# Attention 2: groups 4 and 5 score four heads at once on 32-row tiles, and batch 0's follow-up work is issued some steps earlier

**Profile.** The page is one execution under the profiler, slowest core; times in us unless marked ns, Lnnn a source line. Parts: engine busy times, 40 slices in busy tenths (PEclk is TensorE's granted clock), DMA queues, the critical chain, the costliest instruction groups (busy, mean ns, idle before and its releaser), DMA issues. The chain is left out here.

```text
span 328.8 us, 4067 instructions
## 1 busy us (share of the span) xinstructions
PE 292.4 (89%) x1435; PEld 118.1 (36%) x1440; DVE 228.6 (70%) x252; ACT 231.6 (70%) x352; POOL 57.7 (18%) x44
## 2 busy tenths in 40 slices
PE   8789999899977787777799998999999899999995
PEld 2566443334322222222232232332244344344433
DVE  2792287587998888988924013769999999979121
ACT  5357679442478788888876875789997788778552
POOL 9500320035800000000000010415066000100010
PEclk9799799988999999999999999999999999999999
DMA  7930730044041102202000000352022620000001
GB/s 269 419 164 2 257 128 0 0 128 146 16 179 66 47 21 66 66 3 65 4 2 1 2 0 0 115 158 66 0 96 99 191 60 6 0 2 0 0 32 41
DMA packets 10616, 23.98 MB, mean 73 GB/s; under 512 B 1696, under 2 KB 2080, under 8 KB 10080
## 3 DMA queue, kind: packets, MB, share of 16 engines
q1 hardware_dynamic: 10592, 23.66, 20.9%
HBM read 17.50 MB, written 8.13 MB: 78 GB/s over the span
## 5 line engine op out<-in xcount | busy, mean ns | idle before, releaser
L1584 ACT ACTIVATE prob<-ps 128x512 f32<-128x512 f32 x128 | 70.1, 594 | 23.1 <-PE ps L607 20.6
L1088 DVE TENSOR_REDUCE mx<-ps 128x2 f32<-128x1024 f32 x64 | 76.8, 1222 | 12.2 <-PE ps L592 12.1
L1175 DVE TENSOR_TENSOR prob<-prob,bias_k_exp 128x2048 f32<-128x2048 f32 x32 | 74.0, 2344 | 6.1 <-ACT prob L1555 6.1
L1555 ACT ACTIVATE prob<-ps 128x1024 f32<-128x1024 f32 x64 | 63.1, 1024 | 13.8 <-PE ps L640 9.7
L659 PE MATMUL ps<-prob,vx 128*32 128x512 f32 x512 | 68.2, 604 | 0.4 <-DVE prob L1175 0.2
L607 PE MATMUL ps<-qg,kg 32*128 32x512 f32 x112 | 28.0, 489 | 17.4 <-ACT prob L1584 15.3
L640 PE MATMUL ps<-qg,kg 128*128 128x512 f32 (+1 forms) x112 | 36.2, 451 | 2.4 <-ACT prob L1555 1.3
L607 PEld LDWEIGHTS ps<-qg,kg 32*128 32x128 f32 x112 | 11.1, 181 | 51.0 <-ACT prob L1584 38.6
L1690 POOL TENSOR_SCALAR state_b<-state,gate_b 128x512 f32<-128x512 f32 x8 | 12.5, 1572 | 90.4 <-DVE state L998 90.3
L592 PE MATMUL ps<-kg,qg 32*128 32x512 f32 x112 | 28.0, 495 | 0.3
L1724 POOL TENSOR_SCALAR state_b<-state,gate_b 128x512 f32<-128x512 f32 x2 | 7.2, 3606 | 114.8 <-DVE state L998 114.8
(11 more groups left out here) (204 smaller groups left out, 380.8 us busy)
## 6 DMA issues: line engine op xcount, KB each, us to landing
qg<-split_q SPq DMA_DIRECT2D x14, 256.0 KB, 2.7
kg<-split_k SPq DMA_DIRECT2D x56, 64.0 KB, 2.3
weights<-weights_in SPq DMA_DIRECT2D x1, 2116.0 KB, 13.9
weights<-weights_in SPq DMA_DIRECT2D x1, 1536.0 KB, 9.3
bias_k<-bias_by_key SPq DMA_DIRECT2D x1, 1024.0 KB, 17.6
weights<-bias_by_query SPq DMA_DIRECT2D x1, 1024.0 KB, 4.9
split_q<-rows_q SPq DMA_DIRECT2D x2, 512.0 KB, 7.5
split_k<-rows_k SPq DMA_DIRECT2D x2, 512.0 KB, 8.1
```

The source lines that it names most:

```text
L1088: V.tensor_reduce(dst, ps[:, max_bank(p):max_bank(p) + 2, :], AX.X, ALU.max).then_inc(s["a_max"], 1)
L1175: V.tensor_tensor(four, four, bk_exp[:, kt, :].unsqueeze(1).to_broadcast([P, HG, T]), ALU.mult).then_inc(s["dv_biased"], 1)
L1555: A(prob[:, 2 * n % NPROB:2 * n % NPROB + 2, :], score_pair(n), ACT.Exp).then_inc(s["b_exp"], 2)
L1584: A(prob_of(e), ps[:, score_bank(v, e), :], ACT.Exp).then_inc(s["b_exp"], 1)
```

**Old kernel.**

| | before |
|---|---|
| time, median of 3 | 330.49 us (330.37 to 330.54) |
| the profiled execution's own time | 330.6 us |
| span of that execution | 328.8 us |
| PE busy | 292.4 us (89%) |
| DVE busy | 228.6 us (70%) |
| ACT busy | 231.6 us (70%) |
| DVE L1175, bias product of a round | x32, 74.0 us, mean 2344 ns |
| ACT L1555, exponential of a pair | x64, 63.1 us, mean 1024 ns |
| PE L640, score of a head | x112, 36.2 us, mean 451 ns |

**Computes.**

```python
q, k, v = split_heads(h @ qkv_w.T + bias)        # B = 2, H = 16 heads of 8, T = 512
q, k = unit(q) * sm, unit(k)
attn = softmax(einsum('bhqd,bhkd->bhqk', q, k) + attn_bias)
out  = einsum('bhqk,bhkd->bhqd', attn, v)
x = x + (out @ proj_w.T + proj_b) * g1
h = _ln(x) * (s2 + 1.0) + sh2
x = x + (gelu(h @ fc1_w.T + fc1_b) @ fc2_w.T + fc2_b) * g2
```

**Modification.** In groups 4 and 5 each score product reads only its head's own 32 rows of keys and queries, and the four products of a round, on four different row ranges, are issued one after another. The projection of batch 0 goes to bank 7 in place of bank 0 and is issued at e = 89 and 91 (before 99 and 101). Centre, variance and the first MLP product of batch 0 move from e = 115, 121, 133 to 103, 111, 131; the sums of the second pair of groups are turned and spread at e = 79 and 85 (81 and 91). The matching steps of VectorE and ScalarE move with them. Three waits are written out for the new orders: on `o_norm`, on `s_x` and on `b_exp`.

```diff
         def branch_bank(k, b):
-            return {..., (5, 0): 0, (5, 1): 5, ...}.get((k, b), b)
+            return {..., (5, 0): 7, (5, 1): 5, ...}.get((k, b), b)
...
                     def score(e):
-                        rows = slice(0, P) if i >= 2 else slice(SP * j, SP * (j + 1))
-                        keys = kg[i % RING][:, j, :] if i >= 2 else keys_of(i, j)
+                        rows = slice(0, P) if i in (2, 3, 6, 7) else slice(SP * j, SP * (j + 1))
+                        keys = kg[i % RING][:, j, :] if i in (2, 3, 6, 7) else keys_of(i, j)
...
                     def values(n):
                             if v == BOUNDED and i >= 4 and i % 2 == 0:
                                 pe.wait_ge(s["o_norm"], i // 2 - 1)
+                                if i == 6:
+                                    pe.wait_ge(s_x, 11)
...
                         for e in range(1, NE + back - 2, 2):
-                            if e < NE:
+                            if 64 <= e < 96:
+                                if e % 4 == 1:
+                                    for head in range(e - 1, e + 3):
+                                        score(head)
+                            elif e < NE:
                                 score(e - 1)
                                 score(e)
...
-                            if e % 32 == 17 and 0 <= r < NR - 1:
+                            if e in (49, 79, 113):
                                 turn_sums(r)
-                            if e % 32 == 27 and 0 <= r < NR - 1:
+                            if e in (59, 85, 123):
                                 spread(r)
-                            if e == 99:
+                            if e == 89:
+                                pe.wait_ge(s["o_norm"], 2)
                                 project(0, 0)
-                            if e == 101:
+                            if e == 91:
                                 project(0, 1).then_inc(att[a]["proj"], 1)
-                            if e == 115:
+                            if e == 103:
+                                pe.wait_ge(s["b_exp"], 94)
                                 center(7, 0)
-                            if e == 121:
+                            if e == 111:
                                 variance(7, 0)
+                            if e == 131:
+                                mlp_first(3, 0, 0)
                             if e == 133:
-                                mlp_first(3, 0, 0)
                                 mlp_first(3, 0, 1)
...
-                        keep_warm(3, branch_bank(5, 0))
+                        keep_warm(3, variance_bank(7, 0))
...
                         for n in range(NE // HG):          # VectorE
-                            if n >= 8 and n % 8 == 3:
+                            if n in (11, 18, 27):
                                 invert(n // 8 - 1)
-                            if n >= 8 and n % 8 == 5:
+                            if n in (13, 20, 29):
                                 normalise(n // 8 - 1)
-                            if n == 24:
+                            if n == 22:
                                 update(5, 0, att[1]["proj"], 0)
-                            if n == 30:
+                            if n == 27:
                                 norm(7, 0)
...
                         for n in range(NE // 2):           # ScalarE
-                            if n == 57:
+                            if n == 53:
                                 square(7, 0)
-                            if n == 60:
+                            if n == 56:
                                 root(7, 0)
-                            if c == 3 and i >= 3 and i % 2 == 1:
+                            if n in (27, 41, 59):
                                 widen(i // 2 - 1)
```

More of the change, by code:

```diff
@@ L274, in branch_bank @@
         def branch_bank(k, b):
-            return {(3, 0): 3, (3, 1): 3, (4, 0): 2, (4, 1): 0, (5, 0): 0, (5, 1): 5, (6, 0): 4, (6, 1): 5}.get((k, b), b)
+            return {(3, 0): 3, (3, 1): 3, (4, 0): 2, (4, 1): 0, (5, 0): 7, (5, 1): 5, (6, 0): 4, (6, 1): 5}.get((k, b), b)
         def center_bank(n, b):
```

**Estimate beforehand.** TensorE and VectorE run almost level; once TensorE is relieved, VectorE sets the pace. Its 3.8 us of idle time less 0.4 us left standing gives 3.4 us gained: 330.5 - 3.4 = 327.1 us, range 326.2 to 328.9 us.

**Outcome.** New time over old: 0.9924, so faster.

The changed kernel took 327.5 us (median of 7 executions, 326.63 to 329.05) beside 329.3 us for the kernel before (all 7 of its executions, 328.91 to 330.54). The ratio is 0.9924 with a 95% interval of 0.9896 to 0.9953, so the change makes the kernel faster by 2.5 us, between 1.5 and 3.4 us. The two medians alone lie 1.8 us apart, inside that interval. The profiled execution took 326.91 us, its span is 325.1 us.

What follows compares the result with a forecast made beforehand.

Steps and rivals of the forecast that it cites:

- VectorE would set the pace: Groups 4 and 5: VectorE's floor is its last bias product's end, 304.55 us, less 3.8 us of idle time.
- the 5.4 us of TensorE time saved: Eight rounds of groups 4 and 5: 0.68 us less TensorE time each, 5.4 us in all, not all expected as gain.
- VectorE's 3.8 us of idle time: VectorE's waits up to its last bias product, 3.8 us in all; the forecast expected all but 0.4 us to go.
- 0.4 us of VectorE's idle time would stay: Groups 6 and 7: scores still cost 1.12 us and wait for the exponential two pairs back, leaving 0.4 us idle.
- nothing would be lost behind the last bias product: Behind VectorE's last bias product: TensorE's order stays, except for one MLP product no longer in its way.
- the MLP product that was moved up: Behind the last bias product: one MLP product no longer in TensorE's way, worth 0.1 us, not counted.
- the two projections would help: Batch 0's two projections leave groups 6 and 7 for the relieved groups 4 and 5; no separate gain stated.
- the strongest against it: Groups 5 to 7: moved work stops in-order TensorE a microsecond or more per wait, giving 331.5 us; slower by over 0.2%: 0.05.

**Why the prediction was right, and which of its terms were off.**

The forecast was a gain of 3.4 us; measured are 2.5 us (1.5 to 3.4 us). In the trace, from the bias product of round 14 to the start of the values of round 31, called the stretch here, it is 2.34 us: 47.44 us before and 45.10 us changed. The absolute time came nearer, 327.5 us for a forecast of 327.1 us, and that is luck in part: the kernel before had a median of 330.49 us in the three executions that the forecast started from and 329.3 us in all seven. The main cause is that in groups 4 and 5 the four score products of a round, on four different row ranges, run at once: a round's scores cost TensorE 0.44 us at best in place of 1.12 us, and VectorE, whose bias products are the floor, is no longer kept waiting for them. With all rows put back and everything else of the change kept, the kernel took 330.37 us (ratio to before 1.0008); with the scores changed and everything else as before it took 327.82 us (ratio 0.992), and with the row tiles alone, in the old order, 328.58 us (ratio 0.9925).

The Trainium skill says of this in "TensorE: Matmul & The Clock Gate", under "Why this matters for your kernels", that small products on distinct row groups run concurrently, 3.07 times faster for four of 32 rows and 512 columns, and that a single one takes as long as one on all rows. The trace agrees on the four and shows less: 1.12 / 0.44 = 2.5 times between other products, and a lone pair on 32 rows takes 0.43 us where four take 0.44 us (261.23 to 261.66 us and 262.65 to 263.09 us with the row tiles and the moves, but two heads, values, two heads). What a single one takes no run here shows.

Point by point. In the stretch the forecast's sum becomes 3.4 - 0.8 - 0.5 + 0.2 = 2.3 us: 0.8 us more idle time left on VectorE, 0.5 us lost behind its last bias product, 0.2 us less busy time, which the forecast did not count and whose cause is open.

- That VectorE would set the pace, with the end of its last bias product less its idle time as the floor: right for groups 4 and 5. In the changed kernel VectorE ran without a gap from 255.9 to 286.5 us, and the chain lies on it up to 272.2 us. That the 5.4 us of TensorE time saved would not all come out as gain was right: 2.3 us did. "TensorEngine Tiling (Array Packing)" of the Trainium skill warns of something near it in "Performance Considerations", under "PSUM Bottleneck": tiling speeds up TensorE but not the copying out of PSUM, which may become the limit. The trace shows it one engine further on: ScalarE reads the scores out of PSUM, and the chain fell on VectorE, whose bias products read what ScalarE wrote. Of VectorE's 3.8 us of idle time 2.6 us went.
- That 0.4 us of VectorE's idle time would stay: this is the term that was mis-sized. 1.19 us stayed, in front of the bias products of rounds 27, 28 and 31.
- That nothing would be lost behind the last bias product: off by 0.5 us. The values of round 31 started 0.60 us after it instead of 0.10 us. This goes with the moves of batch 0's work and not with the stop in front of the projection: the distance is 0.60 or 0.61 us in all five kernels with the moves, also with all rows or the projection later, and 0.10 or 0.11 us in the three without. The forecast had taken the MLP product that was moved up for harmless, or worth 0.1 us. In the changed kernel it stands in front of the values of round 30, which start 1.0 us after their bias product (298.96 us, after an end at 297.92 us) in place of 0.06 us before. That it is this product and no other move is likely, and no run shows it alone.
- That the two projections would help by leaving groups 6 and 7 for the relieved groups 4 and 5: as placed they did not. TensorE takes its instructions in order and stood for 1.35 us in front of the projection until VectorE had ended `normalise`, and after that the chain stayed on TensorE almost to the end. The prediction named this way as the strongest against it, but gave it no share of the likeliest case. With the projection issued four heads later the stop was gone, VectorE's idle time fell to 0.19 us, the stretch from 45.10 to 43.91 us, and the time to 326.1 us. With the scores changed and no moves the stretch was 44.68 us, and with the moves alone 48.22 us, against 47.44 us before. So two things are true of the moves: they cost 0.4 us as they stand, which is the 0.5 us at the end of the stretch less a little idle time, and gain 0.8 us (44.68 to 43.91 us) if the projection comes four heads later. The stretches show this; by the times, whose intervals overlap, the three kernels are not told apart.

The order of the scores has a share beside the moves. With the row tiles and the moves, but two heads, values, two heads, the kernel took 330.54 us and the stretch 46.60 us instead of 45.10 us, although the four scores took no longer; VectorE was idle for 2.30 us in place of 1.19 us. The second pair stood behind the values, and `spread` and `project` stopped TensorE for 0.71 and 0.57 us; that this is the reason is argued and not tested. What the order is worth without the moves stays open: the one execution profiled without it lost time to a lower clock, and its time (ratio 0.9925) is no worse than with the order (0.992).

**What to carry to other kernels.**

Where two engines run almost level, work freed on one is worth at most the idle time of the other: add that up first. Then look for the place where the freed engine, in order, stands in front of something moved up; if it carries the chain afterwards, nearly the whole stop is paid (1.19 of 1.35 us here), and issuing the product a few steps later gets it back. Products with few rows pay most if several on different row ranges follow each other directly (four took 0.44 us, two 0.43 us) and their inputs and banks are free.

**What the runs showed of the hardware.**

- The granted clock can fall after a pause of TensorE that did nothing in other executions. With the row tiles alone TensorE waited 1.45 us for a transfer, at 256.2 us; then the granted clock was 0.54 on average from 258 to 260 us and 0.61 from 260 to 262 us, so mostly at its lower level of 1.2 GHz and not at 2.4 GHz, and the values of a round took 1.83 us instead of 1.00 us. In the run with the moves alone TensorE waited 1.50 us at the same place, and the values behind it took 1.00 us.
- GpSimd pays when VectorE has no gaps. Its sum of state and bias after `update`, 1.56 us before, took 5.65 us in the changed kernel, beside a VectorE that ran on; one bias product took 2.69 us in that time instead of 2.28 us. With the row tiles alone it took 7.94 us (283.32 to 291.26 us): VectorE ran on until 290.09 us, no bias product was longer, and the sum ended only after VectorE had fallen idle. Nothing waited for the sum. The rows are from the timelines of GpSimd, first of the kernel before, then of the changed one:

```profile
283.95 1.56 POOL L1690 TENSOR_SCALAR state_b<-state,gate_b 128x512 f32<-128x512 f32 x1 [31.61 <-DVE state L998]
```

```profile
277.36 5.65 POOL L1699 TENSOR_SCALAR state_b<-state,gate_b 128x512 f32<-128x512 f32 x1 [26.33 <-DVE state L1007]
```
